# Routing each batch one iteration earlier, weight subtraction alone on GpSimd, and unread products in TensorE's waits

**Profile.** One profiled execution on the slowest core, in us unless ns is written; L12 is line 12 of the kernel. 1 busy time (PEld: TensorE's weight loads), 2 busy tenths in 40 slices (PEclk: granted clock), 3 DMA queues, 4 the chain that ended last, 5 costly groups with the idle time before them and its releaser, 6 DMA issues.

```text
span 187.6 us, 4486 instructions
## 1 busy us (share of the span) xinstructions
PE 157.8 (84%) x1027; PEld 130.1 (69%) x1027; DVE 133.9 (71%) x470; ACT 120.0 (64%) x308; POOL 111.3 (59%) x161
## 2 busy tenths in 40 slices
PE   3989999997778366899999999999999999999300
PEld 1535666766567253688799999999999999998100
DVE  1878555578785846788767778888887887774584
ACT  6165849885281616167778878888888888887300
POOL 7167999992777787776435554555444444444800
PEclk9999999999988555579999999999999999999955
DMA  4995956995111125433231221112211651040065
GB/s 144 222 309 171 271 167 197 337 386 186 46 57 59 43 71 115 103 114 101 56 88 56 56 45 54 54 57 59 56 50 46 172 176 30 28 142 16 7 176 159
DMA packets 30383, 21.96 MB, mean 117 GB/s; under 512 B 3194, under 2 KB 29189, under 8 KB 30358
## 3 DMA queue, kind: packets, MB, share of 16 engines
q1 hardware_dynamic: 26502, 16.65, 31.1%
q0 software_dynamic: 2272, 4.24, 6.9%
q10 hardware_dynamic: 1584, 0.79, 1.4%
HBM read 15.78 MB, written 6.34 MB: 118 GB/s over the span
## 4 chain that ended last, share of the span: by engine, by line
PE 61%; DVE 10%; SPq 9%; DMA 8%; issue 6%; ACT 3%; POOL 2%; POOLq 0%; DVEq 0%
PE psum L1350 8%; PE psum L1192 5%; PE psum L1220 5%; PE psum L1381 4%; PE psum L1383 4%; PE psum L1382 4%; PE psum L1127 4%; PE psum L1128 4%; PE psum L1129 4%; PE psum L1371 4%; PE psum L1362 4%; PE psum L1161 3%; SPq L417 2%; SPq L421 2%; DMA wmod<-in_L_wmod_dram 2%
## 5 line engine op out<-in xcount | busy, mean ns | idle before, releaser
L561 POOL DMA_INDIRECT y_rows<-y,xg x39 | 45.3, 1162 | 46.1 <-ACT y L733 45.1
L544 POOL DMA_INDIRECT xs_rows<-rows,pos_i x32 | 31.1, 972 | 12.8 <-issue 9.2
L944 DVE TENSOR_TENSOR h2t<-psum,rec 128x512 f32<-128x512 f32 x39 | 27.0, 692 | 15.0 <-PE psum L1129 14.9
L1381 PE MATMUL psum<-rec,zt_hi 128*128 x78 | 25.8, 331 | 0.1
L1350 PE MATMUL psum<-rec,st 128*128 x156 | 23.7, 275 | 0.6 <-ACT st L741 0.6
L487 POOL TENSOR_TENSOR rec<-raw,rec 128x256 fp32r<-128x256 f32 x32 | 22.2, 734 | 1.0 <-ACT rec L635 1.0
L1383 PE MATMUL psum<-rec,zt_hi 128*128 x78 | 22.2, 284 | 0.0
L1382 PE MATMUL psum<-rec,zt_lo 128*128 x78 | 22.2, 284 | 0.0
L745 ACT ACTIVATE ht<-psum 128x256 f32<-128x256 f32 x39 | 15.0, 384 | 10.0 <-PE psum L1383 9.6
L1350 PEld LDWEIGHTS psum<-rec,st 128*128 128x128 f32 x156 | 20.6, 191 | 0.8 <-issue 0.8
L1127 PE MATMUL psum<-rec,xt 128*128 x39 | 19.8, 507 | 1.4 <-DVE h2t L944 1.4
(11 more groups left out here) (191 smaller groups left out, 362.1 us busy)
## 6 DMA issues: line engine op xcount, KB each, us to landing
xg<-xs_rows SPq DMA_DIRECT2D x39, 65.0 KB, 1.9
raw<-in_L_ffn_w_dram SPq DMA_DIRECT2D x8, 256.0 KB, 4.4
raw<-in_L_ffn_wg_dram SPq DMA_DIRECT2D x4, 512.0 KB
rec<-in_L_ffn_b_dram SPq DMA_DIRECT2D x2, 1024.0 KB, 6.9
raw<-y_rows SPq DMA_DIRECT2D x3, 512.0 KB, 4.3
x<-in_L_attn_x_dram SPq DMA_DIRECT2D x4, 256.0 KB, 4.3
rec<-in_L_ffn_w_dram SPq DMA_DIRECT2D x2, 512.0 KB, 6.5
rec<-in_L_ffn_bg_dram SPq DMA_DIRECT2D x1, 1024.0 KB, 10.1
```

The lines of the kernel that those rows point to most:

```text
L544: nc.gpsimd.indirect_dma_start(xs_rows, bass.IndirectOffsetOnAxis(pos_i[:, n:n + 1].bitcast(U32), axis=0), rows[:, b % 2, j, k], None).the ...
L561: nc.gpsimd.indirect_dma_start(y_rows, bass.IndirectOffsetOnAxis(xg[:, t % XR, AT_TO:AT_TO + 1].bitcast(U32), axis=0), y[:, t % YR], None, ...
L944: vec.tensor_tensor(x12[:], psum[:, UP], b12, ALU.add).then_inc(m_x12, 1)
L1381: mm(acc, hi, w_hi, start=False, stop=False, skip_group_check=True)
```

**Starting point.**

| | before |
|---|---|
| time, median of 3 runs | 189.47 us (188.57 to 189.61) |
| profiled execution | 189.34 us, span 187.6 us |
| TensorE busy | 157.8 us (84%) |
| VectorE busy | 133.9 us (71%) |
| ScalarE busy | 120.0 us (64%) |
| GpSimd busy | 111.3 us (59%) |
| mean granted clock of TensorE | 0.909 |

**Computes.**

```python
h = layernorm(x) * (1 + ca) + sa
q, k, v = h @ Wq + bq, h @ Wk + bk, h @ Wv + bv
scores = where(causal, q @ k.T / sqrt(128), -1e30)
m = max(scores, axis=(-2, -1))        # one maximum for a whole batch
e = exp(scores - m)
x = x + ga * (e / sum(e, axis=(-2, -1))) @ v
h = layernorm(x) * (1 + cb) + sb
logits = h @ gate_w + gate_b          # 8 experts, the best 2 of them
probs = softmax(top 2 of logits)
for each expert e:                    # 128 -> 256 -> 256 -> 128
    z = (h @ w1[e] + b1[e]) * (h @ w2[e] + b2[e])
    y = silu(z @ wg[e] + bg[e]) @ w3[e] + b3[e]
    out += (weight of e) * y
x = x + gb * out
```

**Modification.** The new order of each engine stands below. Batch b's second layer norm, gate and routing stand in iteration b + 1. GpSimd keeps the weights and the sends; the normalising of batches 2 and 3 goes to VectorE and ScalarE, and for batches 0 to 2 the second normalising goes from ScalarE to VectorE. The gates of the attention take two VectorE instructions and one of ScalarE in place of four of VectorE. `scores(0)` no longer waits for the gates. The rest of batch 3 (turn, gate, logits, rank) stands between the first tiles. `keep_busy(bank, count)` was in the kernel before: it multiplies constants into a bank whose content nobody reads; it gets new places between iteration 3 and the first tile.

```diff
...
-            return (7, 7, 1, 2)[b]
-
-        def gate_in(b):
-
-            return 7 if b < 2 else 4
+            return 1 if b < B - 1 else 7
+
+        def ranks_in(b):
+
+            return 2 if b < B - 1 else 3
...
-            weights_lo(0)
-            refine1(2, B, 3)
-            normalise1(2)
-            normalise1(3)
             for b in range(2):
                 row_to(b)
-            for n in range(1, 2 * NCH):
+            for n in range(2 * NCH):
                 weights_lo(n)
             for b in range(B):
                 send(b)
...
+            def normalise1(b):
+
+                act.wait_ge(norm1_ready, b + 1)
+                act.wait_ge(xt_ps_ready, b - 1)
+                for j in range(J):
+                    n = b * J + j
+                    ins = ac(xn[:, b % 2, j], x[:, b, j], ACT.Identity, bias=nmr[:, 0, n:n + 1],
+                             scale=rstd[:, 0, n:n + 1])
+                ins.then_inc(xn_ready, 1)
...
+            def guess1(b):
+                act.wait_ge(var1_ready, b + 1)
+                rsqrt_guess(0, slice(b * J, b * J + J), rs1_ready)
+
+            def route_rows(b):
+                h2_take(b)
+                gap_exp(b)
+
+            def qk_rounds(b):
+                for n in range(2):
+                    qk_round(b, n)
+
+            guess1(0)
             ht_take(0)
-            guess1(1, 2, 2)
-            qk_round(0, 0)
-            qk_round(0, 1)
+            guess1(1)
+            act.wait_ge(gates_ps, 1)
+            ac(gates[:], psum[0:B, 3, 0:2 * D].rearrange("p (n d) -> p n d", n=2), ACT.Abs, scale=2.0)                 .then_inc(gates_size, 1)
...
-                if b >= 2:
-                    h2_take(b - 2)
-                    gap_exp(b - 2)
-                if b >= 1:
-                    normalise2(b - 1)
-                if b == 1:
-                    weights_hi(6)
-            h2t_take(B - 1)
+            weights_hi(2)
+            qk_round(1, 0)
+            exps(0)
+            qk_round(1, 1)
+            weights_hi(3)
+            guess1(3)
+            ht_take(2)
+            weights_hi(4)
+            normalise1(3)
+            guess2(0)
+            weights_hi(5)
+            qk_rounds(2)
+            weights_hi(6)
+            exps(1)
+            h2t_take(0)
+            ht_take(3)
+            weights_hi(7)
+            route_rows(0)
+            guess2(1)
+            qk_rounds(3)
+            exps(2)
+            h2t_take(1)
+            route_rows(1)
+            exps(3)
+            guess2(2)
+            h2t_take(2)
+            route_rows(2)
+            guess2(3)
             xt_round(0)
-            h2_take(B - 1)
+            normalise2(3)
             xt_round(1)
-            gap_exp(B - 1)
-            nc.scalar.preload_act_table_set("silu_and_others")
+            h2t_take(3)
...
+            expert.load(0)
+            xt_round(2)
+            bias_g(0)
+            expert.load(1)
+            zt_take(0)
+            route_rows(3)
+            nc.scalar.preload_act_table_set("silu_and_others")
+            xt_round(3)
...
+            dve.wait_ge(gates_size, 1)
+            g_ps = psum[0:B, 3, 0:2 * D].rearrange("p (n d) -> p n d", n=2)
+            done(vec.tensor_scalar(gate_sign[:], g_ps, 0.0, 0.5, ALU.is_ge, ALU.subtract))
+            vec.scalar_tensor_tensor(out=gates[:], in0=gates[:], scalar=0.5, in1=gate_sign[:],
+                                     op0=ALU.max, op1=ALU.mult).then_inc(gates_ready, 1)
+            layer1(2)
+            row_max(0)
+            dve.wait_ge(var1_ready, 3)
+            refine1(2)
+            all_max(0)
+            less_max(0)
+            normalise1(2)
+            v_take(0)
+            layer1(3)
+            v_take(1)
+            total_inverse(0)
+            dve.wait_ge(var1_ready, 4)
+            refine1(3)
+            attended(0)
+            layer2(0)
...
+            for b in range(1, B - 1):
+                row_max(b)
+                refine2_begin(b - 1)
+                all_max(b)
+                refine2_end(b - 1)
+                less_max(b)
+                normalise2(b - 1)
+                v_take(b + 1)
+                total_inverse(b)
+                logits_begin(b - 1)
+                logits_end(b - 1)
+                attended(b)
+                probs(b - 1)
+                positions(b - 1)
+                if b == 1:
+                    layer2(b)
+            row_max(3)
+            all_max(3)
+            less_max(3)
+            layer2(2)
+            first_tiles_begin()
+            total_inverse(3)
+            refine2_begin(2)
+            refine2_end(2)
+            normalise2(2)
+            attended(3)
+            first_tiles_end()
+            layer2(3)
+            logits_begin(2)
+            logits_end(2)
+            probs(2)
+            refine2_begin(3)
+            refine2_end(3)
+            positions(2)
+            expert.load(0)
+            xt_rest(0)
+            xt_rest(1)
             first_sum(0)
             expert.load(1)
             first_product(0)
...
+            xt_rest(2)
+            zt_rest(0)
+            logits_begin(3)
+            first_sum(1)
+            expert.load(2)
+            first_product(1)
+            logits_end(3)
+            xt_rest(3)
...
+                if i == 2:
+                    probs(3)
+                    positions(3)
...
                     pe.wait_ge(v_ready, b)
                     pe.wait_ge(norm2_ready, 2 * b - 2)
-                mm(acc, ones_bf[0:3, :], bv_parts[:].unsqueeze(1).to_broadcast([3, J, P]), start=True, stop=False,
-                   skip_group_check=True)
                 for j in range(J):
-                    ins = mm(acc[:, j * P:j * P + P], ht[:, j * P:j * P + P], wv[:], start=False, stop=(j == J - 1),
-                             skip_group_check=True)
-                ins.then_inc(v_ps_ready, 1)
...
+                    if i == 0 and b >= 2:
+                        rank(b - 2)
...
+                    if (b, j) == (0, J - 1):
+                        turn_x(2)
+                    if 1 <= b < B - 1 and j == 2:
+                        gate(b - 1)
+                        turn_h2(b - 1)
...
+                if b == B - 1:
+                    pe.wait_ge(x1_ready, B)
+                else:
+                    pe.wait_ge(qk_ready, (5, 7, 8)[b])
                     if b >= 1:
...
+                if b < B - 1:
+                    pe.wait_ge(qk_ready, (6, 8, 8)[b])
+                else:
+                    pe.wait_ge(v_ready, B)
+                    pe.wait_ge(norm2_ready, 2 * B)
...
-                pe.wait_ge(logits_ready, B)
                 turn_rows(0)
+                keep_busy(6, 3)
                 turn_rows(1)
-                rank(B - 1)
                 up(0)
+                turn_x2(B - 1)
+                turn_rows(2)
+                expert.load(2)
+                turn_z(0)
+                gate(B - 1)
+                turn_h2(B - 1)
+                up(1)
+                turn_rows(3)
+                expert.load(3)
+
+            def turn_z(t):
+                pe.wait_ge(m_z, t + 1)
+                if t == 0:
+
+                    pe.wait_ge(pos_ready, B - 1)
+                if t >= 1:
+                    pe.wait_ge(m_zt_lo, t)
+                for c in range(FC):
+                    ins = nc.tensor.transpose(psum[:, ZT, c * P:c * P + P], z[:, c * P:c * P + P], ident[:])
...
             project_v(0)
+            scores(0)
+            v_bias(0)
             turn_x(1)
-            for b in range(B):
+            turn_max(0)
+            project_qk(1, 0)
+            spread_max(0)
+            project_qk(1, 1)
+            project_v(1)
+            v_bias(1)
+            values(0)
+            for b in range(1, B):
                 scores(b)
-                if b >= 2:
-                    turn_x2(b - 2)
                 if b + 1 < B:
                     project_qk(b + 1, 0)
                     project_qk(b + 1, 1)
-                if b == B - 1:
-                    gate(b - 2)
+                else:
+                    pe.wait_ge(h2_ready, b - 1)
+                    keep_busy(0, 5)
                 turn_max(b)
                 if b == 1:
-                    turn_x(B - 1)
-                if b == 2:
-                    gate(b - 2)
+                    turn_x(3)
                 spread_max(b)
+                if b == B - 1:
+                    keep_busy(0, 6)
                 if b + 1 < B:
                     project_v(b + 1)
-                if b == 0:
-                    turn_x(2)
-                if b >= 2:
-                    turn_h2(b - 2)
+                    v_bias(b + 1)
+                    turn_x2(b - 1)
                 values(b)
-            gate(B - 2)
-            turn_h2(B - 2)
-            rank(B - 2)
-            turn_x2(B - 1)
-            gate(B - 1)
-            turn_h2(B - 1)
+            keep_busy(5, 1)
+            turn_x2(2)
+            keep_busy(5, 3)
+            gate(2)
+            turn_h2(2)
```

(198 more changed lines are left out.)

45 lines of the change are left out of this document (15 added, 30 removed).

**Estimate beforehand.** GpSimd's row of sends was taken to set the tiles' start, then SyncE's queue to the tenth tile. Sends 6 to 8 us earlier, perhaps 2 us from the clock, less some losses, counted as 6.5 us gain: 183.0 us, range 179.5 to 187.0.

**After the run.** Run time went up by 4.7%.

| | before | after |
|---|---|---|
| time, median | 189.54 us (188.57 to 190.17, 4 runs) | 198.5 us (197.62 to 199.03, 4 runs) |
| profiled execution | 189.34 us, span 187.6 us | 198.01 us, span 196.3 us |
| VectorE busy | 133.9 us | 142.2 us |
| TensorE busy | 157.8 us | 165.8 us |
| mean granted clock | 0.909 | 0.941 |

The change makes the kernel slower: the ratio is 1.0473, with a 95% interval of 1.0409 to 1.0536. The mean granted clock is higher than before, and the time is still 9 us longer. In three of the experiments (short subtractions in the kernel after, GpSimd waiting, and GpSimd waiting with the wait filled) two of four executions ran at a lower granted clock than the others (0.93 to 0.95) and took up to 8 us longer, and the comparisons leave those out.

What follows compares the result with a forecast made beforehand.

Steps and rivals of the forecast that it cites:

- The sends then start near 38 to 40 us.: GpSimd's row of sends: subtractions end near 37 to 39 us, batch 0's positions come about 37; sends 6 to 8 us earlier.
- If batch 1's positions are there 10 us later, the tile loads start as much earlier.: Tile loads after the sends: they start 6 to 8 us earlier if batch 1's positions come 10 us after batch 0's.
- More work on VectorE in iterations 1 and 2 takes something back.: Attention iterations 1 and 2: added VectorE work costs part of the gain; no size given.
- The clock.: First tiles on TensorE: full clock gives perhaps 2 us more, mostly in front of the tenth tile.
- The contrary case: Longer VectorE iterations and batch 3 work between first tiles delay ranking, padding and tenth tile beyond the gain: 190.6 us; slower 0.07.

Runs made afterwards that it cites:

- short subtractions in the kernel after: Kernel after with each GpSimd subtraction cut from 256 to 8 columns, low-part products taking the high parts: 191.2 and 192.9 us, ratio 1.0127; other two executions 195.7 and 196.0 us.
- GpSimd waiting: Kernel after, GpSimd's second and sixth subtraction groups waiting until VectorE has normalised: 192.0 and 193.8 us, ratio 1.0299; other two executions 195.6 and 196.3 us.
- GpSimd waiting with the wait filled: Kernel after, two added GpSimd waits plus seven unread products in TensorE's iteration 1 wait: 191.2 and 192.0 us; other two executions 198.5 and 199.4 us.

**Why the prediction was wrong.**

The forecast was 183.0 us, a gain of 6.5 us, most of it from sends that start 6 to 8 us earlier; measured were 198.5 us, 9 us more than before.

The main cause: the change moved the refining and normalising of layer norm onto VectorE into the stretch in which GpSimd subtracts weights. Beside the subtractions these steps took two to four times as long, TensorE waited 1.63 us for the normalised batch 0 in iteration 1 of the attention (the second of four), and its granted clock then fell to half (0.52 from 37.3 to 43.8 us). The last sends to HBM, and with them the tenth tile, follow the end of the attention part and came 5.7 us late. With TensorE's wait filled with unread products and nothing else changed, the kernel took 194.9 us in place of 198.5 us; when GpSimd was made to wait for VectorE as well, all work kept, it took 191.2 and 192.0 us in the two executions that held a granted clock of 0.97, and 198.5 and 199.4 us in the other two, at 0.93. The kernel before took 189.7 us beside it.

Not all of the longer iterations is collision and clock. Iteration 0 grew by 3.3 us and iteration 1 by 6.0 us; with GpSimd waiting and the wait filled iteration 0 was still 1.5 us longer than before and iteration 1 3.6 us. The work that the change moved there and what is left of the collision are the likely reasons, which was not tested; iteration 3 shrank by 2.8 us in return.

- **"The sends then start near 38 to 40 us."** This is the step that failed first. It took the routing of batch 0 from one iteration to an earlier one and kept the times at which the old iterations stood. GpSimd's subtractions were to end near 37 to 39 us if ScalarE kept up; they ended at 41.6 us, after waits of 1.16, 0.93, 0.29 and 1.94 us for ScalarE's rounded weights. The first send began at 45.27 us, after 3.68 us of waiting for positions that came at 44.95 us, not at 37. It was 46.30 us before.
- **"If batch 1's positions are there 10 us later, the tile loads start as much earlier."** The row of sends did not stay whole. GpSimd waited 1.54 us for batch 1, 5.03 us for batch 2 and 1.18 us for batch 3; the first tile's rows were turned at 71.05 us (70.35 before). The condition was checked for batch 1 alone, while the tenth tile needs all four batches. Even with GpSimd waiting and TensorE's wait filled GpSimd waited 4.79 us for batch 2: the sends began 4 us earlier than in the kernel before and the first tile was turned 2.6 us earlier, but the tenth 0.5 us later. So the forecast gain was not there even with most of the loss mended.
- **"More work on VectorE in iterations 1 and 2 takes something back."** The term had no number, and the loss began in it. Four steps that normalise a batch took 2.87 us in place of 1.11, and small steps of 128x4 elements 0.65 us in place of 0.16. With the subtractions cut to 8 columns, the same four took 1.15 us and the small ones 0.16 us. With the clock at full in both, making GpSimd wait brought 194.9 us to 191.2 and 192.0 us, about 3 us. The trace of before already had one such step, 1.60 us for 128x4 elements at the end of the row of subtractions, against 0.17 us elsewhere.
- **The clock.** The forecast counted on a full clock in the first tiles, worth 2 us, mostly in front of the tenth tile. This part came true: the clock was 1.00 from 74 to 78 us, where it had been 0.50, and TensorE then stood 3.84 us at the tenth tile, behind which the clock fell again (0.57 from 99 to 102 us). What was missed is that the same care was needed earlier: after 1.63 us of waiting in iteration 1 the products ran at half speed from 37.3 to about 44 us. With that wait filled by seven unread products and nothing else changed, the clock held and the kernel took 194.9 us, 3.6 us less. The collision is not the only way to such a fall: with the subtractions cut to 8 columns the traced execution (196.0 us) waited 1.43 us for ScalarE's exponentials at the same place, and its clock was 0.74 from 32 to 45 us, as in the kernel after.
- **The contrary case** named the right chain (longer iterations, late ranking of batch 3, late tenth tile) and priced it at 1 us over the kernel before. It was 9.

The collision bears out the Trainium skill, page "SBUF — State Buffer", section "Who interferes with whom": VectorE and GpSimd share a pair of SBUF ports, and a VectorE step in a two-port mode, or with two SBUF inputs against a GpSimd step that reads SBUF, waits for the other's instruction. The 128x4 steps have two SBUF inputs, and they took about as long as one subtraction (0.69 us). The page speaks of one instruction that blocks another; with the normalising of batches 2 and 3 put back on GpSimd a single VectorE step took 9.40 us, behind a whole row of subtractions, so the measurement goes further than the page.

What stays open: whether the kernel with both edits holds its clock as a rule, since two of its four executions did not. Of the 1.8 us by which its traced execution has the longer span than the kernel before, 0.5 us stand at the tenth tile and 1.2 us between the tenth and the eleventh, where TensorE had waited 2.85 us and its clock was 0.60; how much of the 0.5 us belongs to the moved gate and turns and how much to the rest of the collision was not separated. In the kernel after, 1.8 of the 3.0 us behind the tenth tile were not traced.

**What to carry to other kernels.**

Before moving a step to an idle engine, look at what its neighbour does in that very stretch: a step of 0.33 us can take 0.76 or 9.4 us there, and the trace of the kernel before may already hold one stretched step that tells it. When a term moves to an earlier place in the order, time it anew from what it waits for, and follow every later transfer that hangs on the same row, not the first one alone. Filling TensorE's waits pays only where the next wait does not swallow it: here it paid 3.6 us in iteration 1, while the first tiles gained and the tenth gave it back.

**What was not expected of the hardware.**

One VectorE step of 128x128 elements took 9.40 us while GpSimd had its subtractions in one row: it did not get in between two of them, while in the kernel after, beside a row of eight subtractions in 5.51 us, the four steps took 0.76 to 0.82 us each. It was not the only one: the step of 1.60 us in the kernel before, and the first normalising step of batch 0 in the two kernels with GpSimd waiting (1.68 and 1.15 us), also ended where a row of subtractions did. Why one row let a step in and another did not is open. Short subtractions of 8 columns, of which four take 0.68 us, left VectorE's steps at their usual 0.15 to 0.17 us.
